# Self-attention on one Trainium2 core: quotient and finishing product moved one step in VectorE's program

## What was changed

VectorE's program alone is reordered. `normalise(h)`, the quotient, stood in step 4h+6 behind two of its maxima; it now stands in step 4h+5 behind the first three items of the stream (two maxima and the turned maxima) and ahead of the last maximum of that step. `finish(g)`, the finishing product, stood at the end of its step and now stands ahead of the quotient in it. `combine(g)` stays at the end of the step that it was in.

```diff
-        normalised = {TT * h + TT + 2: h for h in range(NH)}
+        normalised = {TT * h + TT + 1: h for h in range(NH)}
+        combined = {2 * TT * g + 2 * TT + 2: g for g in range(NH // 2)}
...
                 for st in range(STEPS + TAIL):
-                    for key in uses[st][:2]:
+                    for key in uses[st][:3]:
                         read(key)
+                    if st in finished:
+                        finish(finished[st])
                     if st in normalised:
                         normalise(normalised[st])
-                    for key in uses[st][2:]:
+                    for key in uses[st][3:]:
                         read(key)
-                    if st in normalised and normalised[st] % 2:
-                        combine(normalised[st] // 2)
-                    if st in finished:
-                        finish(finished[st])
+                    if st in combined:
+                        combine(combined[st])
```

## What the kernel has to compute

```python
s1 = einsum('bthd,bshd->bhts', q1, k1) * scale;  p1 = softmax(s1);  o1 = einsum('bhts,bshd->bthd', p1, v)
s2 = einsum('bthd,bshd->bhts', q2, k2) * scale;  p2 = softmax(s2);  o2 = einsum('bhts,bshd->bthd', p2, v)
attn = o1 - lam * o2
rms = rsqrt(mean(attn * attn, axis=-1, keepdims=True) + EPS)
attn = attn * rms * gamma * (1.0 - LAMBDA_INIT)
```

## The kernel as it stood

| | |
|---|---|
| median of 3 runs | 1445.43 us |
| profiled execution, own time | 1449.38 us |
| its span | 1447.6 us |
| mean granted TensorE clock | 0.973 |
| busy TensorE / VectorE / ScalarE / GpSimd over the span | 1332.7 / 945.5 / 781.7 / 785.0 us |
| the same from 190 to 640 us (sum of three stretches) | 389.14 / 346.97 / 297.66 / 310.61 us |
| chain of waits from 200 to 720 us, largest shares | issue 16.2%, `self_ps_o` L1831 15.2%, `self_neg_max` L2253 11.5%, `self_ps_s` L1783 11.1% |
| weighted product (L1831) idle for the quotient, 190 to 640 us | 11.1 us in 14 cases (first) and 11.1 us in 14 (second) |
| VectorE maxima idle for scores (L1783), 190 to 640 us | 96.8 us in 102 cases |
| TensorE scores idle for maxima, same stretch | 27.5 us in 86 cases |

### Profiler output for the unedited kernel

The page is one execution under the profiler, slowest core; times in us unless marked ns, Lnnn a source line. Parts: engine busy times, 40 slices in busy tenths (PEclk is TensorE's granted clock), DMA queues, the critical chain, the costliest instruction groups (busy, mean ns, idle before and its releaser), DMA issues.

```text
span 1447.6 us, 20010 instructions
## 1 busy us (share of the span) xinstructions
PE 1332.7 (92%) x6891; PEld 773.7 (53%) x6891; DVE 945.5 (65%) x1541; ACT 781.7 (54%) x1019; POOL 785.0 (54%) x421
## 2 busy tenths in 40 slices
PE   8989988888888888899999798999999999999996
PEld 6877433333333333336787563444443578888885
DVE  7666677877777778743635577888885285444343
ACT  4231366666766666655775664677766433232331
POOL 5333367677677566663674356566667967501011
PEclk9999799999999999999999898999999999999999
DMA  7473212322322232114464487679864356010100
GB/s 280 177 244 131 81 48 68 88 77 78 84 73 72 63 104 68 38 44 162 168 225 140 158 267 194 166 214 262 234 197 148 124 172 259 1 59 1 58 30 29
DMA packets 95277, 184.09 MB, mean 127 GB/s; under 512 B 15300, under 2 KB 17732, under 8 KB 94664
## 3 DMA queue, kind: packets, MB, share of 16 engines
q1 hardware_dynamic: 95176, 182.77, 40.6%
HBM read 113.24 MB, written 68.42 MB: 125 GB/s over the span
## 4 chain that ended last, share of the span: by engine, by line
issue 34%; PE 33%; POOL 15%; DVE 11%; ACT 5%; DMA 2%; SPq 0%; POOLq 0%; DVEq 0%; ACTq 0%
PE self_ps_t L91 6%; PE self_ps_o L1831 6%; PE self_ps_s L1783 5%; DVE self_neg_max L2253 5%; POOL cross_partial L848 5%; PE self_ps_s L91 3%; POOL self_partial L2125 3%; PE self_ps_t L1806 2%; PE self_ps_t L1816 2%; ACT self_probs L1998 2%; PE self_ps_t L1820 2%; PE self_ps_o L91 1%; POOL cross_out L855 1%; POOL f_down_lo L907 1%; POOL f_up_lo L902 1%
## 5 line engine op out<-in xcount | busy, mean ns | idle before, releaser
L2253 DVE TENSOR_REDUCE self_neg_max<-self_ps_s 128x1 f32<-128x512 f32 x512 | 322.7, 682 | 117.9 <-PE self_ps_s L1783 117.9
L1998 ACT ACTIVATE self_probs<-self_ps_t 128x1024 f32<-128x1024 f32 x256 | 248.5, 1021 | 113.6 <-PE self_ps_t L1806 110.0
L2125 POOL TENSOR_TENSOR self_partial<-self_probs 128x1024 f32<-128x1024 f32 x64 | 156.8, 2470 | 159.4 <-ACT self_probs L1998 159.4
L1783 PE MATMUL self_ps_s<-self_k_stack,self_q_stack 48*128 48x512 f32 x512 | 176.6, 446 | 38.2 <-DVE self_neg_max L2253 31.7
L937 DVE TENSOR_REDUCE cross_minima<-self_ps_s 128x32 f32<-128x512 f32 x256 | 162.6, 681 | 28.4 <-PE self_ps_s L522 23.3
L1831 PE MATMUL self_ps_o<-self_probs,self_v 128*32 128x512 f32 x1024 | 141.1, 623 | 22.9 <-DVE self_first L2269 11.9
L2125 POOL TENSOR_TENSOR self_partial<-self_partial,self_probs 128x1024 f32<-128x1024 f32 x64 | 156.9, 2471 | 5.5 <-ACT self_probs L1998 4.5
L707 ACT ACTIVATE cross_probs<-self_ps_t 128x1024 f32<-128x1024 f32 x128 | 125.7, 1021 | 54.0 <-PE self_ps_t L545 52.0
L1783 PEld LDWEIGHTS self_ps_s<-self_k_stack,self_q_stack 48*128 48x128 f32 x512 | 77.5, 193 | 125.0 <-DVE self_neg_max L2253 114.4
L91 PE MATMUL self_ps_t<-f_y_hi,f_up_hi 128*128 128x512 f32 x352 | 137.4, 390 | 1.3 <-DVE f_y_lo L1003 0.8
L91 PE MATMUL self_ps_t<-f_y_lo,f_up_hi 128*128 128x512 f32 x352 | 137.0, 389 | 0.0
(11 more groups left out here) (300 smaller groups left out, 2715.3 us busy)
## 6 DMA issues: line engine op xcount, KB each, us to landing
self_q_stack<-scratch_q SPq DMA_DIRECT2D x192, 64.0 KB, 2.2
self_k_stack<-scratch_k SPq DMA_DIRECT2D x192, 64.0 KB, 2.2
cross_q_stack<-scratch_cq SPq DMA_DIRECT2D x48, 256.0 KB, 5.2
cross_k_stack<-scratch_ck SPq DMA_DIRECT2D x48, 256.0 KB, 7.0
scratch_q<-parts SPq DMA_DIRECT2D x8, 1024.0 KB, 4.0
scratch_k<-parts SPq DMA_DIRECT2D x8, 1024.0 KB, 4.0
scratch_ck<-m_parts SPq DMA_DIRECT2D x16, 512.0 KB, 3.9
scratch_cq<-m_parts SPq DMA_DIRECT2D x16, 512.0 KB, 3.6
```

What stands on the lines that cost most here:

```text
L1783: pe.matmul(bank[:, :], q_stack[rows, h % SLOTS, pair, n * P:(n + 1) * P], k_stack[rows, h % SLOTS, pair, :], start=True, stop=True).then_ ...
L1998: act.activation(probs[:, st % PB, 2 * pair:2 * pair + 2, :], slot[:, :, :], ACT.Exp, scale=SCALE).then_inc(turn_read, 1)
L2125: pool.tensor_tensor(total, former if c == 1 else total, probs[:, st % PB, heads, :], ALU.add).then_inc(added, 1)
L2253: dve.tensor_reduce(neg_max[:, h % 2, col:col + 1], bank[:, :], AX_X, ALU.max, negate=True).then_inc(scores_read, 1)
```

## Forecast, written ahead of the run

It took a TensorE-VectorE loop with three score buffers as the bound; delays of 0.26 us and 0.58 us, 16 times each, summed to 13.4 us, less a little at the ends: 1457 us, 8 times in 10 between 1447 and 1465.

## On the chip

Change in run time: +5.7%.

| | before | after |
|---|---|---|
| median | 1445.49 us (1444.2 to 1457.67, 4 runs) | 1532.46 us (1526.62 to 1537.46, 4 runs) |
| ratio | | 1.057, 95% interval 1.0522 to 1.0619 |
| profiled execution, own time / span | 1449.38 / 1447.6 us | 1536.02 / 1533.6 us |
| mean granted TensorE clock | 0.973 | 0.925 |

The account below looks back on a forecast made before the run.

Parts of the forecast that it names:

- the first link: With the quotient ahead of a step's last maximum, that maximum ends at 448.2 us, delaying TensorE's third score.
- The period of 15.75 us: Predicted time of one group of heads where the change acts, as a loop between TensorE and VectorE.
- The third score waits for the held maximum: TensorE's third score of the step, issued at about 447.1 us, waits for the maximum behind the quotient until 448.25.
- The product is 0.26 us later, after odd groups 0.58: TensorE's first weighted product comes at 449.32 us against 449.06; in the step after an odd group's combining, 0.58 us late.
- After an odd group the combining follows (0.87 us): On VectorE the combining takes 0.87 us, so the next step's first maximum starts at about 451.4 us against 450.84.
- TensorE passes both on … Sum: TensorE carries both delays forward: 16 x 0.26 + 16 x 0.58 = 13.4 us, less a little at the ends.

## Review

### Why the prediction was wrong

The prediction was 1457 us, 12 us slower; measured were 1532.46 us, 87 us slower. The direction was right, and so was the first link. The size was not. (The period of 15.75 us that the prediction gives for a group is the longer of two kinds: two groups took 30.46 us. Nothing in its sum rests on it.)

**The main cause** is the one maximum that the change holds behind the quotient. With that maximum alone put back ahead of the quotient, and everything else of the change kept, the kernel took 1432.48 us: the loss of 87 us became a gain of 13 us (ratio 0.9906, interval 0.9882 to 0.993). By itself the early quotient did no harm. The held maximum cost time in two ways, both made dearer by a falling clock: through TensorE's pause for it, and by shifting the combining into one of GpSimd's sums. With those sums cut to 8 columns the changed kernel took 1486.76 us, 46 us less, so about half of the loss went with what these sums hold, the combining above all (the finishing product is held too, but nothing in the trace waits for it).

**"The third score waits for the held maximum": right.** The trace after the change shows TensorE idle for 0.94 to 0.95 us ahead of the third score, in even and odd groups alike.

**"The product is 0.26 us later, after odd groups 0.58": too much, for the order alone.** With GpSimd's sums cut to 8 columns and the clock at its full level, two groups took 30.85 us in the new order and 30.48 in the old one, which is 6 us over the 16 pairs where the forecast had 13.4.

**"After an odd group the combining follows (0.87 us)": this term failed.** It was taken over from the trace before, as if the instruction had a length of its own. The five maxima moved its start from 2.04 to 2.45 us after the start of GpSimd's pair of sums, just behind the start of the second sum, and it took 2.79 us. With those sums cut it took 0.74 us, so they are what held it. In the three orders in which a sum was under way when the combining started, it ends 0.55 us after the end of that sum: the first of the pair before the change (0.32 us of it were left, and it took 0.87 us) and with the maximum put back (0.52 us left, 1.08 us), the second after the change (2.24 us left, 2.79 us). Two of its operands lie in SBUF; the quotient, which reads one of its own from PSUM, took 0.68 to 0.69 us in every place, and no maximum was slowed. The Trainium skill, "SBUF — State Buffer", "Who interferes with whom", says that a VectorE instruction with two SBUF inputs contends with a GpSimd instruction that reads SBUF, over a shared pair of ports that works as an exclusive lock. The traces agree, by the 0.55 us. The term was held in 14 of 16 cases; 14 x (2.79 - 0.87) = 27 us is an upper estimate of what that costs without the clock, as part of it falls in idle time. With the combining moved directly behind the quotient it took 0.89 us, but only 20 of the 87 us came back, since the held maximum then came later still (pause of 1.88 us).

**"TensorE passes both on … Sum": the step that failed most.** It priced a pause at its own length. After these pauses the clock fell from 2.4 to 1.2 GHz, 16 times instead of 4, and a step of scores and products that takes 2.94 us at the full level (465.81 to 468.75 us before) took 4.59 us (448.02 to 452.61 after), 36% of it lost. Of the 450 us from 190 to 640 us, 150 were at the lower level instead of 18; at 36% that is an estimate of (150 - 18) x 0.36 = 48 us in that part alone, the largest term. TensorE's busy time says the same: 66.5 us more for the same 6891 products.

**Which pause brings the clock down.** Repeated products in the pause behind the combining left the kernel at 1544.0 us, and with GpSimd's sums cut, where no combining is held for a whole sum, the new order was still 35 us slower than the old one with the same cut. In both the clock fell mostly behind the pause for the held maximum (12 of 15 falls and 10 of 11). So that pause is enough, and the held combining adds to it. What isn't settled is how much more a pause of 0.94 us does than two of 0.31 and 0.80 us in the same step of the kernel before. In the profiled executions 3 of the 4 falls of that kernel came at those two pauses, but 7 of 7 in the same order with GpSimd's sums cut; the pause of 0.72 us with the maximum put back had no fall behind it. How often the combining would bring the clock down without a held maximum is open as well: a wait put ahead of it in the old order, meant to show this, was for a sum that had ended 14 us earlier (at 433.16 us, the combining started at 447.23), and changed nothing (1444.76 us, ratio 1.0001).

### What to carry to other kernels

Before moving work into an engine's idle time, list what stands behind it in the program and who waits for that: here one maximum of 0.68 us, whose data had been ready, turned an idle gap into TensorE's wait, and taking the gap only after that maximum was worth 1% instead of costing 6%. When a move shifts later VectorE work by even 0.4 us, as here, check each instruction with two SBUF operands against GpSimd's instructions at its new place, and don't reuse its old duration. Where a change makes TensorE pause in a tight loop, price the products behind the pause at both clock levels.

### What the runs showed of the hardware

- An instruction of VectorE with two SBUF operands beside GpSimd's sums took anything from 0.74 to 2.84 us; a start 0.4 us later in GpSimd's pair of sums cost 1.9 us. It delays GpSimd as well: in the kernel before, the second sum of such a pair took 2.82 us where the median sum took 2.37.
- The end of such an instruction follows from the sum that it ran into, not from its own start: 0.55 us after the sum's end, with 0.32, 0.52 or 2.24 us of the sum left.
- TensorE's clock fell after pauses under 1 us although the engine was busy for 86% of the time, and stayed at the lower level for about 3 to 20 us. The total of these pauses isn't what decides: from 190 to 640 us TensorE was idle for maxima and quotients 49.7 us in the kernel before (27.5 + 22.2), with the clock at the lower level for about 18 us, and 45.7 us in the run with the combining directly behind the quotient, with the clock at the lower level for about 144 us (granted 0.84, 0.85 and 0.83 in the three stretches).
